# Scores of two heads at once on two row halves, and projections in three banks, in a windowed-attention stage

## The edit

The scores of two heads are issued together. Channels 0 to 63 of a pair lie on partitions 0 to 63 and the second head's on 64 to 127; the first head's scores go to bank 0 of one set and the second head's to bank 0 of the other set. `scores_done` becomes two semaphores. Bank 0 of a's set is thereby taken, so its six products pass through banks 2, 3 and 1: their order, the steps of their copies, the banks of the transposes and some waits change with it. The last head's value sums, the output transposes and the output projection move to bank 1, so that the two output transposes share one bank with a copy between them, and the output projection and its addition come a step earlier.

```diff
...
@@ -1077,17 +1077,18 @@
         TABLES = 7
 
 
-        PRODUCTS = ((0, 1, 2), (1, 1, 3), (0, 0, 1), (0, 2, 2), (1, 0, 3), (1, 2, 0))
+        PRODUCTS = ((0, 1, 2), (1, 1, 3), (0, 2, 2), (1, 0, 3), (0, 0, 1), (1, 2, 2))
         PRODUCTS_AT = (0, 0, 2, 3, 4, 5)
-        COPIES_AT = (0, 1, 3, 4, 4, 5)
-        QK = [(t, w, k) for t, w, k in PRODUCTS if w < 2]
+        COPIES_AT = (0, 1, 3, 4, 5, 5)
+        QK = [(t, w) for t, w, k in PRODUCTS if w < 2]
+        QK_BANK = [k for t, w, k in PRODUCTS if w < 2]
         QK_PRODUCT = [n for n, (t, w, k) in enumerate(PRODUCTS) if w < 2]
         ROTARY_AT = (1, 2, 4, 6)
 
-        TURNED = ((0, 0, 1), (1, 0, 3), (0, 1, 0), (1, 1, 2))
+        TURNED = ((0, 1, 2), (1, 0, 3), (0, 0, 1), (1, 1, 3))
         TURN_QK_AT = (7, 8, 8, 9)
         COPY_QK_AT = (7, 8, 9, 9)
-        STATISTICS, ADD_OUT, NORM, SCALE_KEYS, TURN_HN = 0, 3, 3, 5, 6
+        STATISTICS, ADD_OUT, NORM, SCALE_KEYS, TURN_HN = 0, 2, 3, 5, 6
         STEPS = H1 + 2
         DIVISIONS = 3
 
@@ -1099,11 +1100,15 @@
             for i in range(-2, B + 1):
                 turn(seq(i), seq(i + 1), seq(i + 2), seq(i - 1))
 
+        def score_bank(i, h):
+
+            return bank[(i + h) % 2][0]
+
         def o_parts(u):
 
             return [(bank[u][2 + t][:, 0:(H1 - 1) * (HD1 + 1)].rearrange("p (h c) -> p h c", h=H1 - 1),
                      scale[u][:, t, 0:H1 - 1], o_sb[u][:, t, 0:(H1 - 1) * HD1], H1 - 1) for t in range(PT)] + [
-                        (bank[u][0][:, 0:PT * (HD1 + 1)].rearrange("p (t c) -> p t c", t=PT),
+                        (bank[u][1][:, 0:PT * (HD1 + 1)].rearrange("p (t c) -> p t c", t=PT),
                          scale[u][:, :, H1 - 1], o_sb[u][:, :, (H1 - 1) * HD1:], PT)]
 
         with nc.Block() as block:
...
@@ -1211,7 +1216,7 @@
                     pe.wait_ge(hn_ready, PT * (i + 1))
                     if i:
 
-                        pe.wait_ge(v_copied, 2 * (i - 1) + 1)
+                        pe.wait_ge(v_copied, 2 * i)
                     for t in range(PT):
                         ins = nc.tensor.transpose(bank[1 - u][2][:, t * P:(t + 1) * P], hn[u][:, t, :],
                                                   keep.ident[:, :])
@@ -1225,16 +1230,15 @@
                     if n < 2 and i >= 2:
 
                         pe.wait_ge(o_ready, DIVISIONS * (i - 1))
-                    if n == 2 and i >= 2:
-
-                        pe.wait_ge(oT_ready, PT * (i - 1))
-                    if n == 3 or n == 4:
-
-                        pe.wait_ge(rotated, 12 * i + 3 * (n - 2))
-                        pe.wait_ge(squared, 4 * i + n - 2)
-                    if n == 5 and i >= 2:
+                    if n == 2 or n == 3:
+
+                        pe.wait_ge(rotated, 12 * i + 3 * (n - 1))
+                        pe.wait_ge(squared, 4 * i + n - 1)
+                    if n == 4 and i >= 2:
 
                         pe.wait_ge(h_ready, i - 1)
+                    if n == 5:
+                        pe.wait_ge(v_copied, 2 * i + 1)
                     nc.tensor.matmul(bank[u][k][:, :], hnT[u][:, t * P:(t + 1) * P], w_qkv[w][:, :],
                                      start=True, stop=True).then_inc(qkv_done, 1)
 
@@ -1242,32 +1246,37 @@
                     u = i % 2
                     t, w, k = TURNED[n]
                     if w == 0:
-                        pe.wait_ge(rotated, 12 * i + 9 + 3 * t)
-                        pe.wait_ge(squared, 4 * i + 3 + t)
-                        pe.wait_ge(added, 4 * i + 3 + t)
+                        r = QK.index(TURNED[n][0:2])
+                        pe.wait_ge(rotated, 12 * i + 3 * (r + 1))
+                        pe.wait_ge(squared, 4 * i + r + 1)
+                        pe.wait_ge(added, 4 * i + r + 1)
                     else:
                         pe.wait_ge(k_scaled, 2 * i + t + 1)
                         if t == 0:
                             pe.wait_ge(v_copied, 2 * (i + 1))
+                            pe.wait_ge(hnT_ready, min(i + 2, B))
                         else:
-                            pe.wait_ge(v_copied, 2 * i + 1)
-                            pe.wait_ge(hnT_ready, min(i + 2, B))
+                            pe.wait_ge(qkT_ready, 4 * i + 2)
                     for c in range(WC):
                         ins = nc.tensor.transpose(bank[u][k][:, c * P:(c + 1) * P],
                                                   qk[u][:, t, w, c * P:(c + 1) * P], keep.ident[:, :])
                     ins.then_inc(qk_turned, 1)
 
-                def score(i, h):
+                def score(i, c):
+
                     u = i % 2
-                    if h == 0:
+                    if c == 0:
                         pe.wait_ge(qkT_ready, 4 * (i + 1))
+                        if i:
+                            pe.wait_ge(masked_ready, 2 * H1 * i)
                     else:
-                        pe.wait_ge(masked_ready, 2 * (H1 * i + h))
-                    c, lo = h // 2, HD1 * (h % 2)
-                    q, k = (qkT[u][lo:lo + HD1, w, c, :] for w in range(2))
-                    nc.tensor.matmul(bank[u][0][:, 0:P], q[:, 0:P], k[:, 0:P], start=True, stop=True)
-                    nc.tensor.matmul(bank[u][0][:, P:3 * P], q[:, P:], k[:, :], start=True,
-                                     stop=True).then_inc(scores_done, 1)
+                        pe.wait_ge(masked_ready, 2 * (H1 * i + 2 * c))
+                    q, k = ([qkT[u][HD1 * s:HD1 * (s + 1), w, c, :] for s in range(2)] for w in range(2))
+                    for s in range(2):
+                        nc.tensor.matmul(score_bank(i, s)[:, 0:P], q[s][:, 0:P], k[s][:, 0:P], start=True, stop=True)
+                    for s in range(2):
+                        nc.tensor.matmul(score_bank(i, s)[:, P:3 * P], q[s][:, P:], k[s][:, :], start=True,
+                                         stop=True).then_inc(scores_done[s], 1)
 
                 def turn_probs(i, h):
                     u = i % 2
@@ -1282,12 +1291,9 @@
                 def sum_values(i, h):
                     u = i % 2
                     pe.wait_ge(probsT_ready, H1 * i + h + 1)
-                    if h == H1 - 1:
-
-                        pe.wait_ge(masked_ready, 2 * H1 * (i + 1))
                     for j, (t, kt) in enumerate(((0, 0), (1, 0), (1, 1))):
                         dst = bank[u][2 + t][:, h * (HD1 + 1):(h + 1) * (HD1 + 1)] if h < H1 - 1 else \
-                            bank[u][0][:, t * (HD1 + 1):(t + 1) * (HD1 + 1)]
+                            bank[u][1][:, t * (HD1 + 1):(t + 1) * (HD1 + 1)]
                         ins = nc.tensor.matmul(dst, probsT[u][:, h % 2, j * P:(j + 1) * P], v_sb[u][:, kt, h, :],
                                                start=(kt == 0), stop=(j != 1))
                     ins.then_inc(o_done, 1)
@@ -1295,8 +1301,10 @@
                 def turn_outputs(i, t):
                     u = i % 2
                     pe.wait_ge(o_ready, DIVISIONS * (i + 1))
+                    if t:
+                        pe.wait_ge(oT_ready, PT * i + t)
                     for c in range(WC):
-                        ins = nc.tensor.transpose(bank[u][t][:, c * P:(c + 1) * P],
+                        ins = nc.tensor.transpose(bank[u][1][:, c * P:(c + 1) * P],
                                                   o_sb[u][:, t, c * P:(c + 1) * P], keep.ident[:, :])
                     ins.then_inc(o_turned, 1)
 
@@ -1305,14 +1313,16 @@
                     pe.wait_ge(oT_ready, PT * (i + 1))
                     for t in range(PT):
                         for c in range(WC):
-                            ins = nc.tensor.matmul(bank[u][0][:, t * P:(t + 1) * P], oT[u][:, t, c, :],
+                            ins = nc.tensor.matmul(bank[u][1][:, t * P:(t + 1) * P], oT[u][:, t, c, :],
                                                    w_out[:, c, :], start=(c == 0), stop=(c == WC - 1))
                     ins.then_inc(out_done, 1)
 
                 def turn(b, a, n, o):
                     for s in range(STEPS):
-                        if b is not None and s < H1:
-                            score(b, s)
+                        if b is not None and s % 2 == 0 and s < H1:
+                            score(b, s // 2)
+                        if o is not None and s == 0:
+                            turn_outputs(o, 0)
                         if b is not None and 1 <= s <= H1:
                             turn_probs(b, s - 1)
                         if b is not None and s >= 2:
@@ -1322,9 +1332,8 @@
                                 if at == s:
                                     project(a, i)
                         if o is not None and s == 0:
-                            turn_outputs(o, 0)
                             turn_outputs(o, 1)
-                        if o is not None and s == 2:
+                        if o is not None and s == 1:
                             project_out(o)
                         if n is not None and s == TURN_HN:
```

(23 more changed lines are left out.)

## The program it belongs to

```python
def _L0_attn_ref(h, rope_cos, rope_sin, W_q, W_k, W_v, W_o, q_norm_w, k_norm_w):
    q = (h @ W_q).reshape(Bx, Tx, H, C)          # H = 8, C = 64
    k = (h @ W_k).reshape(Bx, Tx, H, C)
    v = (h @ W_v).reshape(Bx, Tx, H, C)
    q = _rms_norm(q, q_norm_w)
    k = _rms_norm(k, k_norm_w)
    q = _apply_rope(...)                         # also k
    sw_mask = (j <= i) & (j > i - WIN)           # WIN = 128
    logits = jnp.einsum('bthc,bshc->bhts', q, k) / np.sqrt(C).astype(np.float32)
    logits = jnp.where(sw_mask[None, None], logits, jnp.float32(-jnp.inf))
    attn = jax.nn.softmax(logits, axis=-1)
    out = jnp.einsum('bhts,bshc->bthc', attn, v).reshape(Bx, Tx, H * C)
    return out @ W_o
...
h = h + _L0_attn_ref(_layernorm(h, axis=-1), ...)
```

## The kernel as it stood

| what | value |
|---|---|
| median of 3 runs | 4374.6 us (4370.89 to 4381.64) |
| the profiled execution's own time | 4369.31 us |
| its span in the profile | 4367.5 us |
| PE (TensorE matmul) busy in the span | 3298.2 us (76%) |
| PEld (weight load) | 2599.8 us (60%) |
| DVE (VectorE) | 2598.0 us (59%) |
| ACT (ScalarE) | 1593.4 us (36%) |
| POOL (GpSimd) | 2137.3 us (49%) |
| the stage of the change, first to last instruction on its banks | about 1236 to 2177 us of the span |

### One profiled run, no edit

One profiled execution on the slowest core, in us unless ns is written; L12 is line 12 of the kernel. 1 busy time (PEld: TensorE's weight loads), 2 busy tenths in 40 slices (PEclk: granted clock), 3 DMA queues, 4 the chain that ended last, 5 costly groups with the idle time before them and its releaser, 6 DMA issues. The chain is left out here.

```text
span 4367.5 us, 70461 instructions
## 1 busy us (share of the span) xinstructions
PE 3298.2 (76%) x23804; PEld 2599.8 (60%) x23804; DVE 2598.0 (59%) x7588; ACT 1593.4 (36%) x3152; POOL 2137.3 (49%) x2266
## 2 busy tenths in 40 slices
PE   5499999999969999999841257637777775999960
PEld 4377777777646666666631245436666664888860
DVE  5567676767546666666447961156776776355542
ACT  3144444444336566665510132212222221444430
POOL 0366666666344444444220017702466767766666
PEclk6599999999889999999955557769988887999985
DMA  5100000000072000000013014420001114666662
GB/s 155 35 20 18 23 18 22 18 22 18 4 313 84 1 1 1 1 1 1 1 39 87 0 35 88 83 74 1 15 30 34 36 34 116 212 208 204 203 189 58
DMA packets 230375, 273.12 MB, mean 63 GB/s; under 512 B 44138, under 2 KB 155626, under 8 KB 229994
## 3 DMA queue, kind: packets, MB, share of 16 engines
q1 hardware_dynamic: 184618, 206.62, 14.9%
q0 software_dynamic: 45440, 62.34, 6.5%
HBM read 129.17 MB, written 139.49 MB: 62 GB/s over the span
## 5 line engine op out<-in xcount | busy, mean ns | idle before, releaser
L2642 POOL DMA_INDIRECT pair_rows<-f_n,f_slots x384 | 379.1, 987 | 160.2 <-issue 108.8
L2654 POOL DMA_INDIRECT f_gath<-done_rows,f_slots x384 | 362.4, 944 | 173.7 <-issue 115.5
L1177 POOL TENSOR_TENSOR w_qk<-w_t 128x512 f32<-128x512 f32 x128 | 162.7, 1271 | 386.1 <-DVE w_t L1448 386.1
L418 POOL DMA_INDIRECT t_q_top<-q_rows,t_top_col x256 | 290.0, 1133 | 96.0 <-issue 70.8
L1470 DVE CUSTOM_DVE_ANT_0 w_masked<-w_bank,w_win_mask 128x128 f32<-128x128 f32 (+1 forms) x512 | 162.1, 354 | 222.1 <-PE w_bank L1269 222.1
L1373 ACT ACTIVATE w_probs<-w_masked,w_bias,w_root 128x128 f32<-128x128 f32 (+1 forms) x512 | 252.7, 542 | 74.3 <-DVE w_bias L1474 74.3
L572 PEld LDWEIGHTS t_sums<-t_v,t_probsT 128*102 128x102 f32 x2048 | 221.5, 178 | 42.7 <-issue 36.1
L733 ACT COPY t_probsT<-t_turned 128x408 f32<-128x408 f32 x256 | 126.9, 496 | 309.9 <-PE t_turned L559 309.9
L2732 PE MATMUL f_bank<-d_mid,d_inv 128*128 128x128 f32 x768 | 179.2, 332 | 70.0 <-ACT d_mid L2971 70.0
L572 PE MATMUL t_sums<-t_v,t_probsT 128*102 128x17 f32 x2048 | 222.0, 242 | 4.8 <-ACT t_probsT L733 4.3
L3394 DVE COPY f_hidT<-f_bank 64x512 f32<-64x512 f32 x160 | 109.2, 682 | 177.7 <-PE f_bank L2903 176.9
(11 more groups left out here) (437 smaller groups left out, 9162.3 us busy)
## 6 DMA issues: line engine op xcount, KB each, us to landing
pair_rows<-w_zeros SPq DMA_DIRECT2D x80, 512.0 KB, 6.5
f_xg<-pair_rows SPq DMA_DIRECT2D x160, 256.0 KB
done_rows<-f_yg SPq DMA_DIRECT2D x160, 256.0 KB
q_xT<-in_xT SPq DMA_DIRECT2D x32, 256.0 KB, 2.8
q_rows<-q_q SPq DMA_DIRECT2D x32, 256.0 KB, 2.8
t_xT<-in_xT SPq DMA_DIRECT2D x32, 256.0 KB, 2.7
t_x<-in_x SPq DMA_DIRECT2D x32, 256.0 KB, 2.8
sum<-r_zeros SPq DMA_DIRECT2D x16, 512.0 KB, 6.0
```

Source lines behind the costliest of these rows:

```text
L418: pool.indirect_dma_start(out=q_top[u][0:TOP, h * HD0:(h + 1) * HD0], out_offset=None, in_=dram["q_rows"], in_offset=bass.IndirectOffsetOn ...
L2642: pool.indirect_dma_start(out=keep.pair_rows[c], out_offset=bass.IndirectOffsetOnAxis(ap=slots[:, t * TOP_K + k:t * TOP_K + k + 1], axis=0 ...
L2654: pool.indirect_dma_start(out=gath[t % GATHERED][:, k, :], out_offset=None, in_=keep.done_rows[c], in_offset=bass.IndirectOffsetOnAxis(ap= ...
```

## A guess before measuring

TensorE, busy 183.27 of 200 us in mid attention stage, was taken to set the pace. Four pairs save about 2.8 us per turn, about 1.0 us is left, 32 turns give 32 us: 4343 us, range 4305 to 4385.

## Measured

Change in run time: -0.93%.

The changed kernel takes 4335.1 us, the median of 4 runs (4330.14 to 4340.05), against 4375.4 us before. The ratio is 0.9907, with a 95% interval of 0.9887 to 0.9927: about 40 us faster. In the profiled executions the span fell from 4367.5 to 4328.4 us, by 39.1 us.

The account below looks back on a forecast made before the run.

Parts of the forecast that it names:

- The overlap: Attention-stage scores: two heads on disjoint row halves, into two banks, run at once on TensorE, as the first stage's row groups do.
- Its size: Score pairs on TensorE: 1.0 us for two heads instead of 1.7 us, four pairs saving about 2.8 us per turn.
- The new wait: Third rotated product: VectorE's rotation waits 1.6 us for head 4's exponential and the square, delaying head 5's mask and last scores.
- the wait hidden altogether: Case where VectorE's wait for the square costs nothing: the whole 2.8 us per turn is kept, giving 4285 us.
- What is left of the saving: Per turn of the attention stage: about 1.0 us of the 2.8 us reaches the end, 32 us over 32 turns.
- the tail of the turn: End of each turn: a chain of VectorE and ScalarE, not TensorE work, so not all of the 2.8 us is kept.
- The way to the other side: Waits at the last three heads exceed the saving: 1 us more per turn, 4407 us; slower by over 0.3% given 0.16.

## Review

### Why the prediction was right

It forecast 4343 us within 4305 to 4385 us, and 4335 us were measured. The kernel got faster, for the reason given: scores of two heads on disjoint row halves run at the same time. But the terms of the sum were off in both directions, and that they partly cancelled is luck: the score work and the waits left more gain than forecast, and a clock that the prediction did not consider took part of it back. A turn below is the loop's work for one sequence; its usual length, called regular, was 28.65 us before and is 26.76 us after the change, and sums go over the first 29 of the 31 turns that lie between the first and the last sequence.

- *The overlap.* The prediction took it that scores on the two halves of the contraction rows, going to two banks, run at the same time, by the example of the kernel's first stage, where eight records on four groups of rows took 1.12 us and four records of the same width on all rows 1.99 us. This is the main cause of the gain. A pair of heads holds TensorE 0.86 us, where one head held it 0.85 us before; with both heads put on the same rows, and nothing else altered, a pair took 1.51 us, the regular turn went from 26.76 back to 28.62 us (28.65 us before the change), and the kernel to 4386.3 us, slightly above the 4375 us of the kernel before. The Trainium skill says of this, in "TensorEngine Tiling (Array Packing)", section Key Properties, that tiles operate independently and can load weights and multiply in parallel; the trace agrees, with 0.86 against 1.51 us.
- *Its size.* The prediction put a pair of heads at 1.0 us and the saving at 2.8 us per turn; with 0.86 us measured it is 8 x 0.85 - 4 x 0.86 = 3.36 us.
- *The new wait.* The forecast said that the third rotated product's square would fall behind the exponential of head 4 on ScalarE, so that VectorE waits 1.6 us, the mask of head 5 comes late and the last score pair with it. So it is: VectorE stands idle 1.60 us, and TensorE waits 0.94 us for that mask. With the square alone put ahead of that exponential, the regular turn fell by 1.12 us to 25.64 us and the kernel to 4293.7 us, 41 us below the changed kernel. Of these, 32.4 us lie in the 29 turns; 7.9 us lie in the last two, where the granted clock was 1.00 instead of 0.85. The prediction's figure for the wait hidden altogether was 4285 us, from a turn 2.8 us shorter than before; the regular turn was then 3.01 us shorter, but 10 of the 29 turns were 1.64 us longer than a regular one, and in each of these the granted clock fell.
- *What is left of the saving.* This is the step that was mis-sized: the forecast left 1.0 us of a regular turn, and 1.89 us are left. It let the wait of VectorE and the tail of the turn take 1.8 us of the saving, while TensorE's waits grew by 1.42 us per turn, from 2.39 to 3.81 us, and the saving was larger: 3.36 - 1.42 = 1.94 us, close to the 1.89 us.
- *What it missed.* The prediction had no term for TensorE's clock, which it read as 1.00 before the change. In 10 of 29 turns it falls to its lower level for a few microseconds behind the waits at the last heads, and the turn lasts 28.40 us, 1.64 us more. With ten transposes of the identity added per turn, whose results nobody reads and which fill two of those waits, no such turn was left among the 29, and the kernel fell from 4335 to 4308.8 us. The sum over the 29 turns is 29 x 1.89 - 10 x 1.64 + 1.67 (one long turn before) = 40.1 us, against 40.2 us measured; so in them the long turns took back 16.4 of 54.8 us, three tenths of what the waits had left. With the waits filled the time is 34 us below the forecast 4343 us and near the lower end of the range, so that the time without them came within 8 us of the forecast is in part luck. The Trainium skill, in "TensorE: Matmul & The Clock Gate", section What's actually happening, has the throttled state as the default and activity as what releases it. The filled waits agree with what it says of activity, with granted clocks of 1.00 in place of 0.97 in the stage; that the throttled state is the default, no run here shows.
- *The way to the other side.* The prediction's strongest way to be wrong, waits at the last heads that cost more than is saved, did not come about: 1.42 us of new waits stood against 3.36 us saved.

### What to carry to other kernels

Two products whose contraction fills half the rows can share TensorE at about the price of one, when they read disjoint row halves: here 0.86 us for two heads and 0.85 us for one. They stood side by side in program order and wrote two banks; whether either is needed was not measured. When an engine that was the limit gets faster, follow each reordered operation in the strict order of the other engines' programs: here one square behind one exponential cost 1.12 us of a turn, where the overlap had brought 1.86 us. Then look at the granted clock turn by turn, since short waits of TensorE, close together, can cost a second time through the clock: here 1.64 us in 10 of 29 turns, on top of the waits themselves.

### What the runs showed of the hardware that was not expected

Four waits of TensorE of 0.31 to 0.94 us near the end of a turn were followed in every third turn by a fall of the granted clock to its lower level (0.53 over 3.53 us), though TensorE was busy 173 of 200 us in the stage. Added transposes that nobody reads, in two of these waits, made the kernel 26 us faster. And the f32 scores of two heads on disjoint row halves held TensorE 0.86 us, 0.01 us more than one head's, so the second head was nearly free; two heads on the same rows held it 1.51 us.
